# One string of steps for scores, pieces and products on TensorE in an attention stage

## The edit

TensorE's work for one group is written as one string of 54 steps: S is a scores step (24), P a piece pair (18), V a product (12), each kind in its own order as before, and the products still two units behind at the start of the string. Before, with PLAN spelled in the same letters, a group was `SSPVP SSPV SSPV SSPV SSPVP SSPVP SSPVP SSPVP SSPVP SSPV SSPV SSPV`. The projection tiles and the transpose of the last group are still put in behind the same products.

```diff
--- before.py
+++ after.py
@@ -276,14 +276,10 @@
         JOBS = [("q", 2, 3), ("v", 2, 1), ("q", 3, 0), ("q", 3, 1), ("v", 3, 0), ("q", 3, 2), ("q", 3, 3), ("v", 3, 1)]
         PIECES_AT = {job: (4 * n + 4, 4 * n + 6) for n, job in enumerate(JOBS)}
 
-        PLAN = ((0, 2, 2), (0, 2, 0), (0, 2, 0), (0, 2, 0), (0, 2, 2), (0, 2, 2),
-                (0, 2, 2), (0, 2, 2), (0, 2, 2), (0, 2, 0), (0, 2, 0), (0, 2, 0))
-        assert sum(map(sum, PLAN)) == MAXES
-
-        def pieces_by(n, slot):
-
-            i, u = divmod(n, NU)
-            return (i + 1) * MAXES + LEAD + sum(map(sum, PLAN[:u])) + sum(PLAN[u][:slot])
+
+
+        ROUND = "SSPVSPVSPSSPVSPSVPSSPVSPSVPSSPVPSSPVPSSPVSPSPVSPSVPSSV"
+        assert [ROUND.count(kind) for kind in "SPV"] == [2 * NU, len(PAIRS), NU]
 
         LEAD = 8
         LAG = 2
@@ -377,7 +373,8 @@
 
 
         LAST = NU * (NQUADS - 1)
-        EARLY_TILE = {LAST + u: i for i, u in enumerate((0, 1, 2, 3))}
+
+        EARLY_TILE = {LAST - LAG + i: i for i in range(TC)}
         EARLY_TURN = LAST + 10
         FIRST, LATE = ORDER[:TC + 6], ORDER[TC + 6:]
         assert FIRST[0][0] == "WO" and FIRST[-2][0] == "TURN1"
@@ -910,21 +907,27 @@
                 pe.wait_ge(act_step, 2)
                 pe.wait_ge(qk_t32, 4 * NC)
                 nc.tensor.matmul(ps_w, ones[:], wsum[:], start=True, stop=True).then_inc(wsum_all, 1)
-                pieces(pieces_by(0, 0))
-                for n in range(NQUADS * NU):
-                    i, u = divmod(n, NU)
-                    for pair in range(2):
-                        scores(i, u, pair)
-                        pieces(pieces_by(n, pair + 1))
-                    if n >= LAG:
-                        product(*divmod(n - LAG, NU))
-                    pieces(pieces_by(n + 1, 0))
+                pieces(MAXES + LEAD)
+                def multiply(n):
+
+                    product(*divmod(n, NU))
                     if n in EARLY_TILE:
                         stage(FIRST[EARLY_TILE[n]])
-                    elif n == EARLY_TURN:
+                    elif n == EARLY_TURN - LAG:
                         stage(FIRST[-2])
-                for u in range(NU - LAG, NU):
-                    product(NQUADS - 1, u)
+
+                for i in range(NQUADS):
+                    at = {"S": 0, "P": 0, "V": -LAG}
+                    for step in ROUND:
+                        if step == "S":
+                            scores(i, *divmod(at[step], 2))
+                        elif step == "P":
+                            pieces(issued[0] + 2)
+                        elif i or at[step] >= 0:
+                            multiply(i * NU + at[step])
+                        at[step] += 1
+                for n in range(NQUADS * NU - LAG, NQUADS * NU):
+                    multiply(n)
 
                 for s in LATE:
                     stage(s)
```

## The program it belongs to

```python
Q = (X @ Wq.T + bq).reshape(B, S, H, d_head) * scale      # B 2, S 1024, H 16, d_head 16
K = (X @ Wk.T + bk).reshape(B, S, H, d_head) * scale
V = (X @ Wv.T + bv).reshape(B, S, H, d_head)
scores = jnp.einsum('bqhd,bkhd->bhqk', Q, K)
causal = jnp.tril(jnp.ones((S, S), bool))
scores = jnp.where(causal[None, None], scores, -jnp.inf)
attn = jax.nn.softmax(scores.astype(jnp.float32), axis=-1).astype(X.dtype)
out = jnp.einsum('bhqk,bkhd->bqhd', attn, V).reshape(B, S, D)
return out @ Wo.T + bo
```

## Where the time went without the edit

| | before |
|---|---|
| time, median of 3 (lowest to highest) | 511.28 us (511.22 to 512.19) |
| profiled execution, its own time | 511.41 us |
| its span in the trace | 509.7 us |
| TensorE matmuls busy | 447.8 us, 88% |
| VectorE busy | 380.2 us, 75% |
| ScalarE busy | 306.3 us, 60% |
| GpSimd busy | 244.6 us, 48% |

### Profiler output for the unedited kernel

The page is one execution under the profiler, slowest core; times in us unless marked ns, Lnnn a source line. Parts: engine busy times, 40 slices in busy tenths (PEclk is TensorE's granted clock), DMA queues, the critical chain, the costliest instruction groups (busy, mean ns, idle before and its releaser), DMA issues. The chain is left out here.

```text
span 509.7 us, 9221 instructions
## 1 busy us (share of the span) xinstructions
PE 447.8 (88%) x3418; PEld 220.0 (43%) x3418; DVE 380.2 (75%) x794; ACT 306.3 (60%) x470; POOL 244.6 (48%) x342
## 2 busy tenths in 40 slices
PE   1899969999999999998788959999899989889995
PEld 1464422323333333323232526746457444447774
DVE  4958987898989898989914373778856757885665
ACT  2377736686868686878568532254542646686662
POOL 5854727212333323242553291374674223497984
PEclk9999967999999999999999998999999989899999
DMA  8946500021313131311111310000000000000112
GB/s 268 319 144 183 165 21 0 3 68 44 88 44 88 44 88 44 88 44 28 41 25 44 67 21 0 1 2 0 2 0 1 1 1 0 3 1 1 42 40 85
DMA packets 23772, 27.35 MB, mean 54 GB/s; under 512 B 7312, under 2 KB 18576, under 8 KB 23728
## 3 DMA queue, kind: packets, MB, share of 16 engines
q1 hardware_dynamic: 22624, 25.85, 18.1%
q10 hardware_dynamic: 1104, 0.92, 0.7%
HBM read 17.97 MB, written 6.55 MB: 48 GB/s over the span
## 5 line engine op out<-in xcount | busy, mean ns | idle before, releaser
L1375 DVE TENSOR_REDUCE parts<-ps 128x1 f32<-128x512 f32 (+2 forms) x288 | 179.1, 683 | 22.1 <-PE ps L782 21.2
L1082 ACT ACTIVATE probs<-ps 128x1024 f32<-128x1024 f32 (+1 forms) x192 | 143.6, 815 | 50.0 <-PE ps L807 49.7
L1256 POOL TENSOR_SCALAR_AFFINE_SELECT probs<-probs 128x512 f32<-128x512 f32 x64 | 43.6, 683 | 123.5 <-ACT probs L1082 123.5
L828 PE MATMUL ps<-probs,v_aug 128*32 128x512 f32 (+3 forms) x768 | 83.7, 509 | 3.6 <-POOL probs L1256 2.3
L782 PE MATMUL ps<-k_st,q_st 48*128 48x128 f16 (+2 forms) x640 | 77.2, 269 | 9.1 <-DVE parts L1375 7.3
L1147 POOL TENSOR_TENSOR h_lo<-h,h_hi 128x512 f16<-128x512 f32 x64 | 74.6, 1196 | 10.7 <-ACT h_hi L467 8.9
L807 PE MATMUL ps<-q_st,k_st 50*128 50x512 f16 (+3 forms) x384 | 58.9, 337 | 9.1 <-ACT probs L1082 7.0
L782 PEld LDWEIGHTS ps<-k_st,q_st 48*128 48x128 f16 x640 | 33.3, 96 | 59.0 <-DVE parts L1375 33.4
L952 ACT ACTIVATE act_out<-ps,sg_sb 128x512 f32<-128x512 f32 x32 | 22.0, 687 | 50.2 <-PE ps L669 50.2
L807 PEld LDWEIGHTS ps<-q_st,k_st 50*128 50x128 f16 x384 | 16.6, 95 | 57.1 <-ACT probs L1082 43.7
L1365 DVE SCALAR_TENSOR_TENSOR h<-ps,su_sb,act_out 128x512 f32<-128x512 f32 x32 | 23.4, 738 | 21.4 <-ACT act_out L952 20.5
(11 more groups left out here) (162 smaller groups left out, 866.6 us busy)
## 6 DMA issues: line engine op xcount, KB each, us to landing
qk_scratch<-qk SPq DMA_DIRECT2D x32, 128.0 KB
rec_b<-rec_scratch SPq DMA_DIRECT2D x32, 128.0 KB, 2.7
x<-in_x SPq DMA_DIRECT2D x4, 512.0 KB, 7.7
q_st<-qk_scratch SPq DMA_DIRECT2D x16, 128.0 KB, 2.7
k_st<-qk_scratch SPq DMA_DIRECT2D x16, 128.0 KB, 2.4
attn<-o_sb SPq DMA_DIRECT2D x32, 64.0 KB, 2.3
out_x<-x SPq DMA_DIRECT2D x3, 512.0 KB, 2.9
w12f<-in_w1t SPq DMA_DIRECT2D x1, 1024.0 KB, 12.5
```

Of the source, the lines that this page charges most:

```text
L828: last = nc.tensor.matmul(ps_o[32 * h:32 * h + 32, at:at + w], v_aug[:, tile, VW * head:VW * head + 32], probs[:, n % 3, h, 0:w], start=j ...
L1082: nc.scalar.activation(probs[:, n % 3, 2 * pair:2 * pair + 2, 0:w], ps_s[:, pair, :, 0:w], ACT.Exp, scale=0.25 / (QS * QS)).then_inc(exp_d ...
L1256: nc.gpsimd.affine_select(out=tri, in_=tri, compare_op=ALU.is_ge, fill=0.0, base=0, pattern=[[0, QUAD], [1, P]], channel_multiplier=-1).th ...
L1375: nc.vector.tensor_reduce(dst, src, axis=AX_X, op=ALU.max).then_inc(max_read, 1)
```

## On the chip

New time over old: 0.9922, so faster.

| | before | after |
|---|---|---|
| median (lowest to highest), 6 runs each | 511.22 us (509.82 to 512.19) | 507.03 us (504.51 to 508.09) |
| ratio, 95% interval | | 0.9922 (0.9894 to 0.9950) |
| profiled execution, its span | 511.41 us, 509.7 us | 504.51 us, 502.8 us |

The change makes the kernel 4.2 us faster. The profiled execution of after is the fastest of its six, so the 6.9 us between the two spans are not the gain; readings inside the attention, at a granted clock of 1.00, are compared instead.

The account below looks back on a forecast made before the run. VectorE's row maxima, and TensorE's feeding of them, were taken to bound the kernel from about 75 to 250 us. Saving 0.75 us a group, 6.8 times, gives 5 us: 506.3 us predicted, range 501.5 to 511.5.

Parts of the forecast that it names:

- What bounds the attention: VectorE, and TensorE's order of feeding it.: Between about 75 and 250 us: VectorE's row maxima and TensorE's timely feeding bound the kernel; VectorE idles about 2.3 us a group.
- Waits of scores hold back the pieces behind them; a pair between two scores takes them out of VectorE's path.: TensorE's order: waits of 2.8 us for banks and 3.0 us for exponentials in 108 us would leave VectorE's path.
- The idle ahead of pieces of four blocks, 0.2 us a pair, mostly stays whatever the order.: VectorE ahead of four-block pieces: 5.0 of 10.3 us of idle, needing more matmuls than two banks cover, mostly stays.
- 0.75 us a group of the 1.2 us that can be had.: VectorE's idle in each group: some 1.2 us left to gain, 0.75 us counted on because one long gap remains.
- The seam between the strings of two groups: At the group's seam the new string keeps one long gap: two scores, a product and two scores.
- The last group and the stages behind keep their order and just start earlier.: Last group and later stages: order unchanged, only an earlier start, with no cost counted.
- 6.8 groups, 5 us.: Pieces run out in the seventh of eight groups, so the gain per group counts 6.8 times: 5 us.
- The rival: Pieces put ahead wait for banks, hold up scores and products, ScalarE starves; seam adds 0.3 us a group: 513.3 us; slower 0.18.

## Afterwards

### Why the prediction was right, and where its size was off

The main cause: a group takes 24.62 us where it took 25.07 us, because VectorE, which sets the pace of the attention, waits less for pieces. With the steps of units 3 to 5 alone taken over, a group took 24.67 us and the kernel 506.9 us (ratio 0.9933, 0.9909 to 0.9958): nearly the whole of the result. There, one pair of pieces goes ahead of the scores of unit 4, right behind a product, so that it is ready when VectorE has done the pair before it (a diagonal pair, which needs mask matmuls besides its scores); and the next pair goes between the two scores of unit 5, ahead of the score that waits for an exponential. Only together do they gain 0.40 us a group: the move alone made it 25.22 us, since the gap of 0.25 us came back as one of 0.41 us a unit later, and pairs between scores alone left it at 25.07 us.

- *What bounds the attention: VectorE, and TensorE's order of feeding it.* Right. VectorE's busy time rose from 22.71 to 23.16 of 25 us with the same reductions, and the group's length moved with VectorE's waits for pieces: 2.1 us of waits in 25.07 us before and 1.5 in 24.62 after, against 3.2 in 26.29 and 3.6 in 26.85 us in two orders that were slower.
- *Waits of scores hold back the pieces behind them; a pair between two scores takes them out of VectorE's path.* Right, with a limit. TensorE's waits for exponentials rose from 3.0 to 4.5 us in 108 us, while its waits for VectorE's banks fell from 2.8 to 0.8 and VectorE's idle fell. But a pair moved forward is missing behind. With the number of pairs that the changed string gives to each unit, but none between two scores, a group took 26.29 us; with the old numbers, one of two pairs between the scores and none behind a product, 26.85 us. TensorE executes in the order of the program; the Trainium skill, PSUM — Partial Sum Buffer (Engine vs sequencer instructions), says that matmuls start and complete in program order. This case's traces agree: in the order with none between two scores, a pair behind a score that waited 0.58 us started only behind that score.
- *The idle ahead of pieces of four blocks, 0.2 us a pair, mostly stays whatever the order.* Right for this order: 5.0 before, 5.2 after, in 110 us. In the traces it stands ahead of four of the six pairs, the diagonal ones, 1.2 us a group before and 1.1 after. The reason given, their extra matmuls, was right too: with the mask matmuls left out it is 0.6 us in 110 and a group takes 23.42 us. Every other order measured had 4.7 us or more; an order made to hide them was not tried.
- *0.75 us a group of the 1.2 us that can be had.* This term was mis-sized: 0.45 us. In the 110 us, some 4.4 groups, single-block pieces lost 2.6 us of idle, 0.6 us a group, but two-block pieces gained 0.6 us and four-block ones 0.2. The seam between the strings of two groups, which the prediction named, gives part back: the new steps of units 8 to 11 alone take away a gap of 0.40 us, widen the one at the seam, ahead of the two-block pieces, from 0.25 to 0.36 us, and gain 0.15 us. The new steps of units 0 and 1 alone make a group 0.11 us longer, though the gap at the seam stays at 0.25 us there: the chain of six reductions behind it takes 3.79 instead of 3.68 us.
- *The last group and the stages behind keep their order and just start earlier.* Wrong for the last group: a term put at nothing that cost 0.94 us. With no pieces left, a product and a tile of the output projection stand between two scores of its second unit, ScalarE waits 0.84 us for the second of them, and from the last row maxima to the last copy of attention output it takes 34.96 us where it took 34.02. The new steps of units 0 and 1 alone lose as much at that place (5.18 us for the stretch, as after the change); those of units 3 to 5 alone leave it at 4.24 us, as before.
- *6.8 groups, 5 us.* By the measured sizes, 6.8 times 0.45 less 0.94 is 2.1 us. The medians are 4.2 us apart, with an interval of 2.6 to 5.4 us, so that some 2 us of the measured gain are not explained by these terms, and that the forecast of 5 us came so near is partly luck. The clock is one candidate, not shown: the kernel before lost 1.0 us in one group of its profile (26.11 us instead of 25.07) to a lower clock, and 0.28 us in another at full clock, and the profile after has no such group, but this is one execution of each. For units 3 to 5 alone, which leave the last group as it was, the sum fits: 6.8 times 0.40 is 2.7 us, measured 3.4 us (2.1 to 4.6). Elsewhere the medians follow the periods only roughly: the move alone, 0.15 us longer a group, had a median 1.1 us below that of before, with an interval that holds no change.

The rival, pieces put ahead that wait for their banks and hold up scores and products, did not come true in this string: in a group, TensorE's waits for banks fell from 0.7 to 0.2 us and ScalarE's waits for scores from 4.8 to 4.4 us, and the gap at the seam grew by 0.11 us and not by 0.3. It is real in another: with the old number of pairs in each unit and none behind a product, those waits were 2.5 and 7.1 us, and the group took 26.85 us. The two edits that lost 0.11 and 0.15 us a group by themselves did not lose it to banks, for which TensorE waited 0.7 and 0.8 us a group, as before.

### What to carry to other kernels

When one engine's program order feeds two consumers, look at each gap of the bounding consumer and ask which instruction stands ahead of the late one; then move that piece of work ahead of the wait, and check the next gap behind it, since a closed gap can come back one step later. Try such moves in sets: two that gained nothing or lost alone gained 0.40 us a group together, while stretches of the string that begin and end with the same amount of work handed out did add up. Look at the last round too, where the string runs without the work that it was made for: there the new order lost 0.94 us, and the middle stretch alone, which leaves that round as it was, gave nearly the whole gain. The period of a steady loop, read between two equal instructions, shows 0.05 us that the times of the whole kernel, which spread over several us, cannot show.

### What the runs showed of the hardware

The granted clock of TensorE falls for short stretches in the middle of the attention in some executions. In the kernel before it was 0.87 on average from 112 to 125 us, and that group took 26.11 instead of 25.07 us. This is the window, and the fall within it, with the columns of the earlier trace rows; the clock is the number ahead of the last two:

```profile
112.00:125.00 13.00, 12.53 (x106) 3.70 (x103) 11.10 (x21) 8.90 (x12) 1.98 (x4) 0.87 0.16 44
113.00:116.00 3.00, 3.00 (x17) 0.79 (x17) 2.05 (x4) 1.16 (x2) 0.00 (x0) 0.50 0.19 57
```

In the kernel with no step between scores, two windows were at 0.86, and groups there took 29.08 and 29.21 us instead of 26.29. The Trainium skill, TensorE: Matmul & The Clock Gate (What's actually happening), has two levels for this clock, 1.2 and 2.4 GHz. This trace agrees: in steps of half a microsecond the clock is 1.00 up to 112.5 us, 0.50, the lower level, from 113.0 to 116.0 and 1.00 again from 116.5 on, and the 0.87 is a mean of both. The busy share just before does not tell when it happens: from 100 to 112 us TensorE was busy 11.15 of 12 us before the fall, and 11.01 us in the kernel with units 3 to 5 alone, which had no fall from 100 to 250 us. The six runs of that kernel lay within 1.4 us, all at a mean clock of 0.972; 21 runs of before, taken with it, spread from 506.2 to 512.7 us at mean clocks of 0.956 to 0.976. Whether the order of the pieces makes the falls rarer was not settled.
